# Norm, router and experts of a routed feed-forward block: three stages against one

**Trace summary.** The page is one execution under the profiler, slowest core; times in us unless marked ns, Lnnn a source line. Parts: engine busy times, 40 slices in busy tenths (PEclk is TensorE's granted clock), DMA queues, the critical chain, the costliest instruction groups (busy, mean ns, idle before and its releaser), DMA issues. The chain is left out here.

```text
span 4316.7 us, 69426 instructions
## 1 busy us (share of the span) xinstructions
PE 3570.7 (83%) x21662; PEld 2252.6 (52%) x21662; DVE 2733.0 (63%) x5656; ACT 2283.8 (53%) x5203; POOL 1781.3 (41%) x1799
## 2 busy tenths in 40 slices
PE   4899797999779996989978667668699688597986
PEld 2466474666556664746656434346477232474332
DVE  3577575776566775857757544557466487465784
ACT  1565455665455564555645434456344366485664
POOL 0688424887128882268852111125223011121011
PEclk8899898999899998989989888889899699797898
DMA  0211111111121111211102100011000000110000
GB/s 23 64 36 38 41 67 61 38 36 28 68 72 39 38 37 45 80 42 38 38 18 82 71 1 8 5 69 70 31 1 1 29 6 8 55 71 35 5 6 15
DMA packets 74343, 163.77 MB, mean 38 GB/s; under 512 B 27424, under 2 KB 28704, under 8 KB 65568
## 3 DMA queue, kind: packets, MB, share of 16 engines
q1 hardware_dynamic: 74016, 159.79, 11.8%
HBM read 97.99 MB, written 1.97 MB: 23 GB/s over the span
## 5 line engine op out<-in xcount | busy, mean ns | idle before, releaser
L481 POOL TENSOR_TENSOR by_head<-by_head,small 128x128 f32<-128x128 f32 (+3 forms) x1024 | 783.0, 796 | 148.4 <-DVE small L510 147.4
L438 ACT ACTIVATE by_head<-psum,small 128x128 f32<-128x128 f32 (+3 forms) x1024 | 535.7, 533 | 454.5 <-DVE small L506 454.5
L1029 PE MATMUL psum<-h_parts,w_parts 128*128 128x512 f32 x2304 | 600.9, 399 | 92.3 <-DVE w_parts L1125 92.3
L1195 POOL TENSOR_TENSOR x<-x,tmp 128x512 f32<-128x512 f32 x200 | 275.3, 1378 | 931.9 <-DVE tmp L1178 644.8
L1029 PEld LDWEIGHTS psum<-h_parts,w_parts 128*128 128x128 f32 x2304 | 444.6, 193 | 191.8 <-DVE w_parts L1125 95.7
L506 DVE TENSOR_REDUCE small<-psum 128x1 f32<-128x128 f32 (+3 forms) x1024 | 429.0, 479 | 80.0 <-PE psum L363 78.1
L1029 PE MATMUL psum<-parts,w_parts 128*128 128x512 f32 x1440 | 405.8, 399 | 70.3 <-DVE parts L1130 66.3
L1130 DVE TENSOR_TENSOR parts<-tmp,parts 128x512 fp32r<-128x512 f32 x448 | 353.4, 796 | 78.4 <-ACT parts L1081 77.4
L800 DVE TENSOR_REDUCE tmp<-psum 128x1 f32<-128x512 f32 x512 | 326.4, 680 | 100.3 <-PE psum L663 100.3
L373 PE MATMUL psum<-const,by_head 128*128 128x128 f32 x2560 | 374.8, 275 | 10.1 <-ACT gates L445 7.2
L373 PEld LDWEIGHTS psum<-const,by_head 128*128 128x128 f32 x2560 | 293.6, 141 | 158.8 <-issue 134.5
(11 more groups left out here) (249 smaller groups left out, 6253.8 us busy)
## 6 DMA issues: line engine op xcount, KB each, us to landing
gates<-gates_by_expert SPq DMA_DIRECT2D x54, 1024.0 KB, 5.4
tmp<-tmp SPq DMA_DIRECT2D x768, 64.0 KB, 2.0
w<-l0f_experts_dram SPq DMA_DIRECT2D x36, 384.0 KB, 3.0
w<-l0f_attn_dram SPq DMA_DIRECT2D x4, 1408.0 KB, 6.7
h<-x SPq DMA_DIRECT2D x20, 256.0 KB, 2.3
w<-l2f_experts_dram SPq DMA_DIRECT2D x9, 514.5 KB, 3.5
w<-l1f_experts_dram SPq DMA_DIRECT2D x9, 448.0 KB, 3.3
s<-x SPq DMA_DIRECT2D x3, 1024.0 KB, 5.1
```

Source lines behind the costliest of these rows:

```text
L438: nc.scalar.activation(probs(u), s_bank(u), ACT.Exp, bias=neg_max(u), accum_out=row_sum(u))\
L481: nc.gpsimd.tensor_tensor(probs(u), probs(u), row_inv(u).to_broadcast([P, width(u // 2)]), ALU.mult)\
L1029: ins = nc.tensor.matmul(bank, w_part(a, slot, name, f), values(b), start=first and i == 0, stop=last and i == 2)
L1195: nc.gpsimd.tensor_tensor(acc, acc, part(c), ALU.add).then_inc(s["acc_done"], 1)
```

**Timings so far.**

- median of 3 runs: 4328.98 us (4327.64 to 4330.77)
- profiled execution, its span: 4318.42 us, 4316.7 us
- TensorE (PE) matmuls busy: 3570.7 us, 83% of the span
- VectorE (DVE), ScalarE (ACT), GpSimd (POOL) busy: 2733.0, 2283.8, 1781.3 us
- granted TensorE clock, mean: 0.904
- loads of gates of one expert: 1024 KB each, 54 issues, 5.4 us to landing
- loads of weights of a gated expert: 384 KB each, 36 issues, 3.0 us to landing

**Task.**

```python
# eight blocks in a row; 2048 tokens of 128 features
x = _layernorm(x + L0_attn(x)); x = _layernorm(x + L0_ffn(x)); ...; x = _layernorm(x + L2_ffn(x)); ...
# L0_ffn, one of 4 layers: after its attention
    res = x = jnp.clip(res + h, -100.0, 100.0)
    h = _rms(x, ln2_w[l])
    topv, topi = jax.lax.top_k(jax.nn.softmax(h @ wr[l]), 2)          # 8 experts
    topv = topv / jnp.sum(topv, axis=-1, keepdims=True)
    comb = jnp.sum(jax.nn.one_hot(topi, 8) * topv[..., None], axis=-2)
    for e in range(8):                                                # FF = 256
        out = out + comb[..., e:e + 1] * ((jax.nn.silu(h @ wg[l][e]) * (h @ wu[l][e])) @ wd[l][e])
    x = jnp.clip(res + out, -100.0, 100.0)
# L2_ffn, once: after its attention
    out1 = _layernorm(x + attn_out, ln1_g, ln1_b)
    top_g, top_i = jax.lax.top_k(jax.nn.softmax(out1 @ Wr), 2)
    top_g = jax.nn.softmax(top_g)                                     # gate = top_g where e was chosen
    for e in range(8):                                                # F = 512
        acc = acc + gate * (gelu(out1 * msk @ We1[e] + be1[e]) @ We2[e] + be2[e])
    x = _layernorm(out1 + acc, ln2_g, ln2_b)
```

**Change tried.** One function, `routed_experts_stage`, takes the place of the three stages in both routed blocks. Weights are loaded at the stage's start. The norm takes its logarithm and exponential for two chunks at a time; products of constants, whose result nothing reads, stand ahead of its products and behind them. Experts 0 and 1 are written out in an opening form: they need no gates, their results are kept whole (in `tmp3` and `tmp4`), and GpSimd multiplies them by gates that are loaded later and takes half of the rests of the hidden values. TensorE forms the logits within expert 0; VectorE makes the choice in pieces between its other work; the gates are transposed and stored within expert 1. Experts 2 to 7 run in the loop as before. The weights of the pair come from a tanh of half the difference, in place of an exponential and a reciprocal.

```diff
...
+def routed_experts_stage(nc, m, sh, router_weights, weights, first, scratch, norm_weight, norm_bias=None, offset=None):
...
+    FT, LAG = sh.tiles, {"gated": 3, "gelu": 4}[sh.kind]
+    U = NC * FT
+    gelu = sh.kind == "gelu"
...
+    lg_bank, comb_bank = m.psum[:, 1 if gelu else 5, 0:128], m.psum[:, 3 if gelu else 4, 0:128]
+    LOGITS_AT = {4: (0, 1), 6: (2, 3)} if gelu else {2: (0, 1), 3: (2, 3)}
+    COPY_AT = 8 if gelu else 4
+    CHOOSE_AT = tuple((0, k) for k in ((9, 10, 11, 12, 16) if gelu else (5, 6, 7, 8, 9))) + ((1, 2), (1, 3))
+    EXPS_AT = ((0, 14), (1, 1)) if gelu else ((1, 1),)
+    TURN_AT = (1, 6) if gelu else (1, 5)
+    COMB_AT = (1, 7) if gelu else (1, 6)
...
+            load_weights(0, 0)
+            sp.dma_start(w_router, router_weights).then_inc(s["router_loaded"], 16)
+            load_weights(1, 1)
+            sp.wait_ge(s["y_done"], NC)
+            load_weights(2, 0)
+            sp.wait_ge(s["comb_copied"], 1)
+            sp.dma_start(scratch.rearrange("e (t k) -> (e t) k", k=P), comb_t).then_inc(s["stored"], 16)
+            sp.wait_ge(s["stored"], 16)
+            for e in range(2):
+                load_gates(e, late_gates(e), late_loaded[e])
+            load_gates(2, m.gates[:, 0, :], gates_loaded[0])
+            sp.wait_ge(s["y_done"], 2 * NC)
+            load_weights(3, 1)
+            load_gates(3, m.gates[:, 1, :], gates_loaded[1])
+            with sp.Fori(2, NE // 2) as r:
+                for slot in range(2):
+                    refill(2 * r + slot, slot)
+            sp.wait_ge(s["y_done"], NC * (NE - 1))
+            load_weights(NE - 2, 0)
+            sp.wait_ge(w_loaded[0], 16 * (NE // 2 + 1))
...
+            def logits(c):
+                pe.wait_ge(s["router_loaded"], 16)
+                pe.wait_ge(s["normed"], c + 1)
+                pe.wait_ge(s["log_ready"], 2)
+                for t in range(4 * c, 4 * c + 4):
+                    last = nc.tensor.matmul(lg_bank[:, t * NE:(t + 1) * NE], m.h[:, t * P:(t + 1) * P], w_router,
+                                            start=True, stop=True)
+                last.then_inc(s["logits"], 1)
...
+            def expert(e, slot, opening):
+                pairs = 2 if opening and not gelu else 3
+                g_bank, u_bank = (lambda k: m.psum[:, 2 * (k % pairs), :]), (lambda k: m.psum[:, 2 * (k % pairs) + 1, :])
+                pe.wait_ge(s["w_split"], e + 1)
+                for k in range(U + LAG):
+                    if opening and slot == 0:
+                        for c in LOGITS_AT.get(k, ()):
+                            logits(c)
+                    if opening and (slot, k) == TURN_AT:
+                        pe.wait_ge(s["comb"], 1)
+                        nc.tensor.transpose(comb_bank, comb, m.ident[:]).then_inc(s["comb_t"], 1)
+                    c, f = k // FT, k % FT
+                    if k < U:
+                        if k >= pairs:
+                            pe.wait_ge(s["h_done"], U * e + k - pairs + 1)
+                        if opening and slot == 0 and f == 0:
+                            pe.wait_ge(s["h_split"], c + 1)
+                        last = product(g_bank(k), slot, "g", f, lambda i: h_part(i, c), True, True)
+                        if not gelu:
+                            last = product(u_bank(k), slot, "u", f, lambda i: h_part(i, c), True, True)
+                        last.then_inc(s["gu_ps"], 1)
+                    k -= LAG
+                    if k >= 0:
+                        c, f = k // FT, k % FT
+                        if f == 0 and opening and slot == 0 and c < 2:
+                            pe.wait_ge(s["log_ready"], 2)
+                        elif f == 0:
+                            pe.wait_ge(s["y_done"], NC * e + c - 1)
+                        wait_hidden(pe, e, k, opening)
+                        last = product(y_bank(c), slot, "d", f, lambda i: hidden_part(i, k), f == 0, f == FT - 1)
+                        last.then_inc(s["y_mm"], 1)
+            def keep_clock(n):
+                for _ in range(n):
+                    nc.tensor.matmul(m.psum[:, 0, 0:256], m.ident_bf[:], m.const_bf[:], start=True, stop=True)
+            keep_clock(8)
+            if gelu:
+                for c in range(NC):
+                    pe.wait_ge(s["ready"], c + 1)
+                    nc.tensor.matmul(mean_bank(c), m.mean_w[:], x(c), start=True, stop=True).then_inc(s["mean_ready"], 1)
+            for c in range(NC):
+                pe.wait_ge(s["squared"], c + 1)
+                nc.tensor.matmul(var_bank(c), m.mean_w[:], squares(c), start=True, stop=True).then_inc(s["var_ready"], 1)
+            if gelu:
+                pe.wait_ge(s["centred"], NC)
+            keep_clock(6)
+            for slot in range(2):
+                expert(slot, slot, True)
+            with pe.Fori(1, NE // 2) as r:
+                for slot in range(2):
+                    expert(2 * r + slot, slot, False)
...
+            def expert(e, r, slot, opening):
+                for k in range(U):
...
+                    else:
+                        if k >= 3:
+                            act.wait_ge(s["h_done"], U * e + k - 2)
+                        pairs = 2 if opening else 3
+                        nc.scalar.activation(gate_act(k), m.psum[:, 2 * (k % pairs), :], ACT.Silu)\
+                            .then_inc(s["act_done"], 1)
+                    if k:
+                        round_hidden(e, k - 1)
+                    if k == U // 2:
+                        round_weights(e + 1, r + slot, 1 - slot)
+                    if opening and slot == 0 and k < 2:
+                        round_h(k + 2)
+                    if opening:
+                        if (slot, k) == (0, COPY_AT):
+                            act.wait_ge(s["logits"], NC)
+                            nc.scalar.copy(m.big[:, 0:128], lg_bank).then_inc(s["lg_copied"], 1)
+                        if (slot, k) in EXPS_AT:
+                            exps(EXPS_AT.index((slot, k)))
+                        if (slot, k) == COMB_AT:
+                            act.wait_ge(s["comb_t"], 1)
+                            nc.scalar.copy(comb_t, comb_bank).then_inc(s["comb_copied"], 1)
+                round_hidden(e, U - 1)
+            for c in range(NC):
+                act.wait_ge(s["centred"] if gelu else s["ready"], c + 1)
+                nc.scalar.activation(squares(c), centred(c) if gelu else x(c), ACT.Square).then_inc(s["squared"], 1)
+            round_weights(0, 0, 0)
+            for i in range(2):
+                act.wait_ge(s["var_ready"], 2 * i + 2)
+                nc.scalar.activation(two(m.tmp3, i), m.psum[:, 4 + 2 * i:6 + 2 * i, :], ACT.Ln, bias=m.eps[eps])\
+                    .then_inc(s["log_ready"], 1)
+                if i:
+                    round_h(0)
+                    round_h(1)
+                act.wait_ge(s["log_ready"], i + 1)
+                nc.scalar.activation(two(m.tmp3, i), two(m.tmp3, i), ACT.Exp, scale=-0.5).then_inc(s["rstd_ready"], 1)
+            for slot in range(2):
+                expert(slot, 0, slot, True)
+            with act.Fori(1, NE // 2) as r:
+                for slot in range(2):
+                    expert(2 * r + slot, r, slot, False)
...
+            def choose(i):
+                if i == 0:
+                    dve.wait_ge(s["lg_copied"], 1)
+                    largest(lg, m1)
+                elif i == 1:
+                    first_of_them(oh1)
+                elif i == 2:
+                    link(nc.vector.scalar_tensor_tensor(l2, oh1, -1e30, lg, ALU.mult, ALU.add))
+                    largest(l2, m2)
+                elif i == 3:
+                    first_of_them(oh2)
+                    if gelu:
+                        link(tt(eq, lg, over_e(m1), ALU.subtract))
+                    link(tt(d, m2, m1, ALU.subtract))
...
+                elif i == 4 and gelu:
+                    dve.wait_ge(s["exps"], 1)
+                    link(nc.vector.tensor_reduce(z, eq, AX.X, ALU.add))
+                    link(nc.vector.reciprocal(p1, z))
+                    link(tt(p2, d, p1, ALU.mult))
+                    link(tt(d, p2, p1, ALU.subtract))
+                    dve.sem_inc(s["probs"], 1)
+                elif i == 5:
+                    dve.wait_ge(s["exps"], 2 if gelu else 1)
+                    link(nc.vector.tensor_scalar(w1, d, -0.5, 0.5, ALU.mult, ALU.add))
+                    link(nc.vector.tensor_scalar(w2, d, 0.5, 0.5, ALU.mult, ALU.add))
+                elif i == 6:
+                    link(tt(oh1, oh1, over_e(w1), ALU.mult))
+                    link(tt(oh2, oh2, over_e(w2), ALU.mult))
+                    tt(comb.rearrange("p (e t) -> p t e", e=NE), oh1, oh2, ALU.add).then_inc(s["comb"], 1)
...
+            def take_y(e, r, slot, c, opening):
+                dve.wait_ge(s["y_mm"], U * e + c * FT + FT)
+                gate = m.gates[:, slot, c * CH:(c + 1) * CH]
...
+                elif opening:
```

(261 more changed lines are left out.)

**After the run.** The kernel now needs 1.7% less time.

The changed kernel takes 4246.11 us (median of 4, 4244.81 to 4255.51) against 4328.31 us in the same comparison: ratio 0.9826, 95% interval 0.9803 to 0.9849, so 82 us less. A second comparison of the same two kernels gave 4252.95 against 4318.61 us, ratio 0.984 (0.9797 to 0.9882), 66 us less. The profiled execution took 4255.51 us (span 4253.4 us), against 4318.42 us before.

A forecast was written before the change was run, and what follows sets the result against it. Routed stages were held bound by short stages waiting for each other, not by an engine; net 16 us in each of four gated layers plus 22 us in gelu, 86 us, gave 4240 us, range 4205 to 4278.

The forecast's parts named there:

- 28 us off a gated stage and 34 us off the gelu stage: Norm to first expert product: experts start from the norm's output, some 11 us into a gated stage, 14 us into gelu.
- The logits' 6.97 us now stand in TensorE's full stretch: Opening experts: the logits move among TensorE's expert products and give back their whole 6.97 us per stage.
- Logits and choice cost 10 us of the opening: Experts 0 and 1: logits give back 6.97 us on TensorE, the choice in VectorE's gaps perhaps 3 us.
- Late gates, three loads in a row, may hold expert 2 for 2 us: Start of expert 2: gates loaded after a late transpose may arrive late and delay it by 2 us.
- The prediction's slower outcome, 4345 us: Routed stages: VectorE cannot take the choice, late gates stall the loop, over 30 us lost per stage; slower chance 0.04.

**Why the prediction was right, and what it mis-sized.**

The main cause of the gain is the road from the norm to the first expert product, which the change cuts from 39.4 to 10.2 us in the mean of four gated stages and from 47.8 to 14.9 us in the gelu stage. Two runs take it apart for a gated stage, in this order. With everything in one stage, but choice and weight loads still one behind the other, it is 28.1 us (11.3 us less). With the weights loaded at the stage's start as well it is 20.7 us (7.4 us less). With the router hidden behind the experts it is 10.2 us (10.5 us less). In times, the three kernels stand at 0.997, 0.989 and 0.983 of the time before: loading ahead is the largest single piece, 4307.3 to 4266.6 us, hiding the router the next, 4266.6 to about 4250 us.

The first 11.3 us are not the barriers alone. In the first gated stage the logits end 14.7 us after the norm's start instead of 21.1 us (half of them now run within the norm, where a barrier and a small load stood between), from the gates' store to the next load pass 1.7 us instead of 3.2 us, and from that load to the rounding of the weights 3.1 us instead of 6.0 us (in the kernel before, one semaphore stood for an expert's weights and its 1024 KB of gates, and the rounding waited for both). No run parts these. The 11.3 us bought little net, 8.2 us in the five stages together, because experts 2 to 7 give most of it back. Into them falls the late gating: GpSimd multiplies the results of experts 0 and 1 by their gates and adds them to `x`, mostly while TensorE is at experts 2 and 3.

- "28 us off a gated stage and 34 us off the gelu stage" was right: 29.2 us and 32.9 us.
- "The logits' 6.97 us now stand in TensorE's full stretch" was the right mechanism with the wrong size. The same 32 products take 2 x 1.85 us between expert products, at a granted clock of 1.00 (2.4 GHz). Before, TensorE had idled for 6.56 us ahead of the logits, and the clock over them was 0.50 (1.2 GHz). The window of the logits in the kernel before and in the changed kernel, where expert products stand among them (busy us, then the clock):

```profile
511.30:518.20 6.90, 6.90 (x32) 6.83 (x32) 0.00 (x0) 0.00 (x0) 0.00 (x0) 0.50 0.01 2
515.10:520.30 5.20, 5.20 (x41) 4.89 (x40) 3.78 (x6) 3.15 (x7) 0.42 (x1) 1.00 0.00 0
```

- "Logits and choice cost 10 us of the opening" was an upper size for the gated stage: experts 0 and 1 together grew from 39.7 to 44.5 us, and with the router left out they took 38.2 to 39.5 us. In the gelu stage they grew by 11.5 us, 10.6 of them the router's, as forecast.
- "Late gates, three loads in a row, may hold expert 2 for 2 us" is the step that failed, in size and in cause. Experts 2 and 3 lost 6.4 us in a gated stage and 8.7 us in the gelu stage. With GpSimd's multiplications and additions for experts 0 and 1 left out, and all loads kept, expert 2 of the gelu stage fell from 31.8 to 23.2 us, its length before (23.1 us), and the stretches of experts 2 to 7 lost 32.5 of the 44.9 us that they had grown by. No wait of VectorE for a load of gates shows in expert 2. VectorE's subtractions in that expert, which read two tiles of SBUF, took 1529 ns beside GpSimd's work and 725 ns without it, and TensorE waited for them. In the gated stages the longer waits are the smaller part: over experts 2 and 3 TensorE's idle time grew from 3.1 to 5.1 us, but its busy time, for the same products, from 33.5 to 37.8 us, at a granted clock of 0.92 where it had been 1.00. Without GpSimd's late work three of the four gated stages were back at 1.00 there, and one at 0.96. The prediction put no price on that work at all. Experts 2 and 3 of the first gated stage, before, after, and without the late work:

```profile
575.88:612.38 36.50, 33.42 (x146) 26.74 (x145) 29.37 (x43) 20.68 (x35) 10.29 (x9) 1.00 0.21 79
```

```profile
555.63:598.10 42.47, 37.54 (x147) 28.81 (x146) 34.68 (x42) 19.61 (x34) 35.44 (x23) 0.92 0.28 112
```

```profile
557.64:595.16 37.52, 34.30 (x148) 27.11 (x147) 29.69 (x43) 19.39 (x34) 9.01 (x7) 1.00 0.31 128
```

- Not foreseen either: experts 4 to 7 of a gated stage take 76.5 us, against 73.8 before (73.0 in the three stages where the clock was 1.00), nearly all of it in TensorE's busy time at a clock of 0.96 to 0.98, and the stage ends 1.1 to 1.8 us later after the last expert.

The sum by the trace: a gated stage gains 29.2 - 4.9 - 6.4 - 2.7 - 1.5 = 13.7 us (16 forecast), the gelu stage 32.9 - 11.5 - 8.7 - 1.3 = 11.4 us (22 forecast). Four times 13.7 and 11.4 make 66 us, where 86 were forecast. The prediction's slower outcome, 4345 us, asks for some 32 us given back in each of the five stages, against 28 and 34 us taken off; measured are 15.5 us in a gated stage and 21.5 us in the gelu stage. The forecast time of 4240 us was met within 6 us, and that closeness is in part luck: it leant on a time before of 4329 us, and the kernel before came out at 4317.5 and 4318.6 us in the two later comparisons, so the trace's 66 us is the surer measure of the change, three quarters of the gain that was forecast.

One thing more follows from the record, as an estimate and not from a run. Only hiding the router makes late gating necessary. With the choice ahead of expert 0 and the late gating still in, the five stages took 974.7 us. In that kernel the loads of the late gates are issued 9.6 us (first gated stage) and 10.2 us (gelu stage) before VectorE takes the first result of expert 0, and such a load lands after 5.4 us in the median, so VectorE could gate the results itself:

```profile
527.34 0.82 SPq L1264 DMA_DIRECT2D by_head<-gates_by_expert  x2
...
536.96 0.68 DVE L1500 COPY tmp<-psum 128x512 f32<-128x512 f32 x1
```

Its experts 2 and 3 took 40.6 us (gated) and 54.9 us (gelu). At the 37.8 and 46.3 us that they took in the changed kernel without GpSimd's late work, the five stages would take about 955 us, as long as in the changed kernel. So the hiding may be worth nothing net; no kernel with the choice ahead and without late gating was run.

On VectorE and GpSimd, the Trainium skill's page "SBUF — State Buffer", section "Who interferes with whom", says that a VectorE instruction with two SBUF inputs contends with a GpSimd instruction that reads SBUF, and that one with at most one SBUF input does not, outside the two-port modes. The traces agree with the first in the 1529 and 725 ns, and with the second: a product of VectorE with one input in PSUM, which ran from 571.33 to 572.00 us beside a GpSimd addition from 570.34 to 571.96 us, kept its 0.67 us. The page calls the port an exclusive lock; here a pair of the two takes about 1.70 us (GpSimd's starts at 3717.68 and 3721.08 are two pairs apart), less than the 1.29 + 0.69 = 1.98 us that the two take alone (GpSimd's at 519.88 us, VectorE's at 516.94 us), so their spans overlap in part. Rows of the changed kernel, timeline, first gated stage and gelu stage:

```profile
570.34 1.62 POOL L1585 TENSOR_TENSOR x<-x,tmp 128x512 f32<-128x512 f32 x1
...
571.33 0.67 DVE L1517 TENSOR_TENSOR tmp<-tmp,psum 128x512 f32<-128x512 f32 x1
...
3715.11 9.84 DVE L1490 TENSOR_TENSOR parts<-tmp,parts 128x512 fp32r<-128x512 f32 x6 [0.36 <-ACT parts L1378]
...
3717.68 1.62 POOL L1596 TENSOR_TENSOR x<-x,tmp 128x512 f32<-128x512 f32 x1
...
3719.26 1.74 POOL L1591 TENSOR_TENSOR tmp<-tmp,by_head 128x512 f32<-128x512 f32 x1
...
3721.08 1.62 POOL L1596 TENSOR_TENSOR x<-x,tmp 128x512 f32<-128x512 f32 x1
```

Six subtractions in 9.84 us: one for each of GpSimd's instructions.

**What to carry to other kernels.**

Before hiding a short serial stage behind a long one, see how much of the gap is loads and barriers that need no hiding: here loading the weights at the stage's start was worth more (4307.3 to 4266.6 us) than running the router under the experts (4266.6 to about 4250 us). Charge to the hiding what it makes necessary elsewhere: here the late gating, which took back 32.5 us over five stages. Work that is deferred to an idle engine is not free when that engine shares a way to memory with one that feeds the critical path: price it by that engine's mean time beside it, not by its idle time. And price moved work at the clock of the stretch that it moves into; the logits cost about half there (3.70 against 6.97 us).

**What the runs showed of the hardware that was not expected.**

GpSimd's 16 late instructions in a stage doubled VectorE's two-tile subtractions in expert 2 of the gelu stage, 725 to 1529 ns, and cost 32.5 us in five stages. The granted clock in experts 2 to 7 of the gated stages fell to 0.94 to 0.96 (0.98 to 1.00 before); with GpSimd's late work left out it was 0.97 to 0.99. In the changed kernel the falls stand at ends of experts, where TensorE waits for VectorE. A wait of nearly the same length stood there before (1.54 us against 1.61 us), and in three of the four stages no fall came with it. The products right behind such a wait, first gated stage, before:

```profile
591.67 1.66 PE L1029 MATMUL psum<-parts,w_parts 128*128 128x512 f32 x6 [1.54 <-DVE parts L1130]
```

and after, where the same six take 2.93 us:

```profile
593.94 2.93 PE L1296 MATMUL psum<-parts,w_parts 128*128 128x512 f32 x6 [1.61 <-DVE parts L1490]
```

The windows of an expert, before:

```profile
594.20:612.40 18.20, 16.66 (x74) 13.33 (x73) 14.69 (x21) 10.99 (x18) 5.12 (x4) 1.00 0.21 79
```

and after:

```profile
596.00:615.40 19.40, 17.79 (x73) 14.04 (x72) 14.84 (x21) 9.70 (x17) 4.98 (x5) 0.94 0.21 75
```

What tips the clock there stays open; no run took it apart.
